# A state-space scan beside a mixture of experts: seven of eight looped tiles' products on GpSimd, and one pair's second layer in another step

## The diff under test

Of eight looped tiles, only tile 7 keeps its product on VectorE. Tiles 0, 2, 4 and 6 get their g rows by DMA, as before; tiles 1, 3 and 5 get them through bank 5 and ScalarE's copies (before: 1 and 5). The two halves of a copied tile stand in two neighbouring steps, instead of two steps apart. Of the second layers, that of step 0 of eight goes into step 7 ahead of it; the output rows of a group are spread over the steps 0, 1, 3 and 5 instead of 1, 3 and 5. The counting functions follow.

```diff
-YPART = {1: (0, 6), 3: (6, 11), 5: (11, 16)}
+BY_DMA, BY_ACT = (0, 2, 4, 6), (1, 3, 5)
+YPART = {0: (0, 2), 1: (2, 7), 3: (7, 12), 5: (12, 16)}
...
         def vector_tile(i):
-            return i < NPRE or i >= LATE or i % 4 == 3
+            return i < NPRE or i >= LATE or i % 8 == 7
...
+        ACT_TILES = [i for i in range(NPRE, LATE) if i % 8 in BY_ACT]
+        DMA_TILES = [i for i in range(NPRE, LATE) if i % 8 in BY_DMA]
...
         def copy_step(i, k):
-            return {(NPRE + 1, 0): 28, (NPRE + 1, 1): 29, (NPRE + 5, 0): 30}.get((i, k), i - 8 + 2 * k)
+            return i - (6 if i % 8 < 5 and i >= NPRE + GRP else 5) + k
...
+        def second_layer_in(it, s):
+
+            i = it * SL + s
+            n = (i + 1 - NPRE) // 2
+            return (pair_in(n - 2), pairs_until(n - 1)) if i % GRP == GRP - 1 or i % 2 == 0 and i % GRP else (None, 0)
...
                     if not beyond(it, c) and g_rows_dma(it, c):
-                        n = by_gpsimd(it, c - 2 * NGS)
                         sp.wait_ge(xs_stored, 16)
-                        if not isinstance(n, int) or it * SL + c - 2 * NGS >= NPRE:
-                            sp.wait_ge(u_pool, n + 3)
+                        if by_dma(it, c) >= NGS:
+                            before = DMA_TILES[by_dma(it, c) - NGS]
+                            sp.wait_ge(u_pool, by_gpsimd(0, before) + 3)
                         load_g(it + c // SL, c % SL)
...
-                    done, middle, taken = ((pair_in(n - k) if moe and s % 2 == 0 else None) for k in (2, 1, 0))
+                    middle, taken = ((pair_in(n - k) if moe and s % 2 == 0 else None) for k in (1, 0))
+                    done, _ = second_layer_in(it, s)
...
                     for k, c in copies(it, s):
                         act.wait_ge(ga_bcast, 2 * by_act(it, c) + k + 1)
-                        if k == 0 and not (isinstance(it, int) and it * SL + c - 8 < NPRE):
-                            act.wait_ge(u_pool, by_gpsimd(it, c - 8) + 3)
-                        nc.scalar.copy(GS[:, act_slot(c), 512 * k:512 * k + 512], ps[:, 5, :]).then_inc(g_copied, 1)
+                        if k == 0 and by_act(it, c) >= 2:
+                            act.wait_ge(u_pool, by_gpsimd(0, ACT_TILES[by_act(it, c) - 2]) + 3)
+                        nc.scalar.copy(GS[:, act_slot(it, c), 512 * k:512 * k + 512], ps[:, 5, :]).then_inc(g_copied, 1)
...
                     if done is not None:
-                        second_layer(done, pairs_until(n - 1))
+                        second_layer(done, copied)
                     if middle is not None:
 
-                        c = s + 3 - s % 4
-                        pe.wait_ge(g_used, 2 * by_vector(it, c) + 1 + s % 4 // 2)
+                        c = s + 7 - s % 8
+                        pe.wait_ge(g_used, 2 * by_vector(it, c) + max(2 - (c - s) // 2, 0))
```

More of the change, by code:

```diff
@@ L286, in vector_tile, with dma_slot, act_slot @@
         def vector_tile(i):
-            return i < NPRE or i >= LATE or i % 4 == 3
+            return i < NPRE or i >= LATE or i % 8 == 7
         def on_gpsimd(it, c):
-            return not vector_tile(it * SL + c) if isinstance(it, int) else c % 4 != 3
+            return not vector_tile(it * SL + c)
         def by_gpsimd(it, c):
-            if isinstance(it, int):
-                return sum(not vector_tile(i) for i in range(it * SL + c))
-            return (it - PRE) * (SL // 4 * 3) + c // 4 * 3 + min(c % 4, 3)
+            return sum(not vector_tile(i) for i in range(it * SL + c))
         def by_vector(it, c):
-            if isinstance(it, int):
-                return sum(vector_tile(i) for i in range(it * SL + c))
-            return NPRE + (it - PRE) * (SL // 4) + c // 4
+            return sum(vector_tile(i) for i in range(it * SL + c))
+        ACT_TILES = [i for i in range(NPRE, LATE) if i % 8 in BY_ACT]
+        DMA_TILES = [i for i in range(NPRE, LATE) if i % 8 in BY_DMA]
         def by_dma(it, c):
-            if isinstance(it, int):
-                return sum(not vector_tile(i) and i % 2 == 0 for i in range(it * SL + c))
-            return (it - PRE) * (SL // 2) + (c + 1) // 2
+            return sum(i < it * SL + c for i in DMA_TILES)
         def by_act(it, c):
[L312 to L320, removed]
+            return sum(i < it * SL + c for i in ACT_TILES)
+        def dma_slot(it, c):
+            return by_dma(it, c) % NGS
+        def act_slot(it, c):
+            return by_act(it, c) % 2
         def g_rows_dma(it, c):
-            return on_gpsimd(it, c) and c % 2 == 0
+            return on_gpsimd(it, c) and c % 8 in BY_DMA
         def g_copy_act(it, c):
-            return on_gpsimd(it, c) and c % 4 == 1
+            return on_gpsimd(it, c) and c % 8 in BY_ACT
         def two_g(it, c):
@@ L346, in copies @@
             return [(k, i - n + s) for i in range(n, n + 10) for k in range(2)
-                    if NPRE <= i < LATE and i % 4 == 1 and copy_step(i, k) == n]
+                    if i in ACT_TILES and copy_step(i, k) == n]
         def spread_out(it):
@@ L478, in load_g @@
                 two_rows = g_d[bass.ds(block_no * CH + 2 * pair, 2), b, :]
-                sp.dma_start(gslot[dma_slot(c)], two_rows.unsqueeze(0).broadcast_to((N, 2, L)))\
-                    .then_inc(s_gs[dma_slot(c)], 16)
+                n = dma_slot(block_no, c)
+                sp.dma_start(gslot[n], two_rows.unsqueeze(0).broadcast_to((N, 2, L))).then_inc(s_gs[n], 16)
             def store_parts(q, kind, split, first, second):
@@ L691, in body @@
                     if not beyond(it, c) and on_gpsimd(it, c):
-                        rows = gslot[dma_slot(c)] if g_rows_dma(it, c) else GS[:, act_slot(c), :]
+                        rows = gslot[dma_slot(it, c)] if g_rows_dma(it, c) else GS[:, act_slot(it, c), :]
                         if g_rows_dma(it, c):
-                            pool.wait_ge(s_gs[dma_slot(c)], (by_dma(it, c) - dma_slot(c)) * 16 // NGS + 16)
+                            pool.wait_ge(s_gs[dma_slot(it, c)], by_dma(it, c) // NGS * 16 + 16)
                         else:
@@ L1395, in body @@
                     n = (it - PRE) * (SL // 2) + i
-                    done, middle, taken = ((pair_in(n - k) if moe and s % 2 == 0 else None) for k in (2, 1, 0))
+                    middle, taken = ((pair_in(n - k) if moe and s % 2 == 0 else None) for k in (1, 0))
+                    done, copied = second_layer_in(it, s)
                     if not beyond(it, s + DLEAD):
```

## The computation

```python
def attn(x, ...):                              # x is the normalised input, (2, 1024, 256), N = 64
    delta, B, C = split(norm(x) @ x_proj_w.T)
    delta = softplus(delta @ dt_proj_w.T + dt_proj_b)
    def step(h, (dt, b, xt, c)):
        h = exp(dt[:, :, None] * A) * h + dt[:, :, None] * b[:, None, :] * xt[:, :, None]
        return h, einsum("bdn,bn->bd", h, c)
    y = scan(step, 0, ...)
    return (y + x * D_param) @ out_proj_w.T

def ffn(x, ...):
    shared = relu2(x @ w_up_shared) @ w_down_shared
    route_w = top-6 of 64 experts, of 4 of 8 groups, weights normalised and times 2.5
    a = relu2(einsum("th,ehi->tei", x, w1_experts)) * route_w
    return shared + einsum("tei,eih->th", a, w2_experts)

out = x + attn(norm(x)) + ffn(norm(x))
```

## Where the time went without the edit

| | |
|---|---|
| time before, median of 3 runs | 1002.79 us (991.62 to 1006.06) |
| the profiled execution's own time | 998.47 us |
| its span in the trace | 996.7 us |
| TensorE matmul, busy | 812.6 us (82%) |
| VectorE, busy | 855.1 us (86%) |
| ScalarE, busy | 589.9 us (59%) |
| GpSimd, busy | 549.8 us (55%) |
| mean granted clock of TensorE | 0.878 |

### Its profile

The page is one execution under the profiler, slowest core; times in us unless marked ns, Lnnn a source line. Parts: engine busy times, 40 slices in busy tenths (PEclk is TensorE's granted clock), DMA queues, the critical chain, the costliest instruction groups (busy, mean ns, idle before and its releaser), DMA issues.

```text
span 996.7 us, 19386 instructions
## 1 busy us (share of the span) xinstructions
PE 812.6 (82%) x6995; PEld 506.3 (51%) x6996; DVE 855.1 (86%) x690; ACT 589.9 (59%) x948; POOL 549.8 (55%) x372
## 2 busy tenths in 40 slices
PE   1967954787467999998999998999999677888987
PEld 1725632144124666665666665666665344444545
DVE  5699699978799999999999999999999966877852
ACT  3672126422245877887787888887887633444441
POOL 5000568664446766675666676667666744445540
PEclk9989886587556998999999999999999877788899
DMA  9649624523347899999899999899999423224323
GB/s 332 212 172 334 228 74 163 191 96 116 115 140 216 284 304 310 278 307 298 263 302 300 295 313 336 272 304 288 297 315 323 144 71 83 70 80 112 88 63 106
DMA packets 175982, 214.18 MB, mean 215 GB/s; under 512 B 49009, under 2 KB 135922, under 8 KB 175666
## 3 DMA queue, kind: packets, MB, share of 16 engines
q1 hardware_dynamic: 166674, 187.78, 59.0%
q0 software_dynamic: 9216, 25.18, 8.1%
HBM read 141.46 MB, written 71.30 MB: 213 GB/s over the span
## 4 chain that ended last, share of the span: by engine, by line
PE 52%; ACT 11%; DVE 10%; issue 6%; another core or an unknown queue 2%; SPq 1%; DMA 1%; DVEq 0%; ACTq 0%
PE ps L1349 20%; PE ps L1360 9%; DVE H L1211 7%; PE ps L1466 6%; PE ps L1419 6%; ACT ps L867 5%; PE ps L1457 4%; PE ps L1427 3%; DVE U L1188 2%; ACT YO L949 1%; ACT GS L928 1%; PE ps L1454 1%; ACT RL L916 1%; PE ps L1270 1%
## 5 line engine op out<-in xcount | busy, mean ns | idle before, releaser
L1211 DVE TENSOR_TENSOR_SCAN H<-ps,U 128x1024 f32<-128x1024 f32 x256 | 581.2, 2283 | 30.5 <-ACT ps L867 26.6
L867 ACT ACTIVATE ps<-ps,Acur 128x1024 f32<-128x1024 f32 x256 | 279.0, 1090 | 213.4 <-PE ps L1360 170.5
L699 POOL TENSOR_TENSOR U<-X,B 128x1024 f32<-128x1024 f32 x94 | 223.5, 2379 | 143.7 <-DVE H L1211 124.1
L1349 PE MATMUL ps<-H,CB 128*32 128x128 f32 x4096 | 250.9, 395 | 5.9 <-issue 5.7
L1360 PE MATMUL ps<-PK,sel 24*128 24x512 bf16 x836 | 156.2, 431 | 107.0 <-DVE H L1211 54.5
L1349 PEld LDWEIGHTS ps<-H,CB 128*32 128x32 f32 x4096 | 138.8, 127 | 94.3 <-issue 43.6
L1360 PEld LDWEIGHTS ps<-PK,sel 24*128 24x128 bf16 x836 | 43.3, 93 | 224.2 <-issue 218.6
L685 POOL DMA_INDIRECT xg_d<-XN,slot x96 | 98.1, 1022 | 72.4 <-issue 29.8
L1188 DVE TENSOR_TENSOR U<-ps,B 128x1024 f32<-128x1024 f32 x69 | 83.3, 1208 | 61.5 <-remote 52.5
L699 POOL TENSOR_TENSOR U<-GS,B 128x1024 f32<-128x1024 f32 x47 | 112.6, 2396 | 30.1 <-DVE H L1211 26.8
L724 POOL DMA_INDIRECT WE<-yg_d,slot x66 | 62.5, 946 | 61.1 <-DVE H L1211 44.4
(11 more groups left out here) (196 smaller groups left out, 789.1 us busy)
## 6 DMA issues: line engine op xcount, KB each, us to landing
X<-g_d SPq DMA_DIRECT2D x94, 512.0 KB, 6.5
WE<-w_exp_dram SPq DMA_DIRECT2D x160, 256.0 KB, 4.3
xg_d<-CB SPq DMA_DIRECT2D x20, 1024.0 KB, 10.5
XG<-xg_d SPq DMA_DIRECT2D x80, 256.0 KB, 5.4
yg_d<-YO SPq DMA_DIRECT2D x80, 256.0 KB, 5.5
PK<-pk_d SPq DMA_DIRECT2D x64, 128.0 KB
pk_d<-H SPq DMA_DIRECT2D x12, 256.0 KB
X<-x_dram SPq DMA_DIRECT2D x4, 512.0 KB, 5.6
```

Of the source, the lines that this page charges most:

```text
L699: nc.gpsimd.tensor_tensor(U[:, c % 4, :], rows, B2[:, b * L:(b + 1) * L], ALU.mult).then_inc(u_pool, 1)
L867: nc.scalar.activation(a_tile(c), a_tile(c), ACT.Exp, scale=Acur[:, b, pair:pair + 1]).then_inc(a_ready, 1)
L1211: V.tensor_tensor_scan(H[:, (s // GRP % 2) * GRP + s % GRP, :], a_tile(s), U[:, s % 4, :], 0.0, ALU.mult, ALU.add).then_inc(scan_done, 1)
L1349: ins = mm(o, CB[:, b, 16 * j + i, :], hb[:, :, :, 16 * j + i], start=(i == 0), stop=(i == 15))
```

## Timing with the edit

The kernel now needs 7.8% more time.

The changed kernel took 1075.68 us (1065.36 to 1079.52, 10 runs); the kernel before, measured beside it, took 998.35 us (988.72 to 1006.06, 10 runs). The ratio is 1.0776, with a 95% interval of 1.0727 to 1.0824: the change is slower by 7.8%, some 77 us. The profiled execution took 1074.04 us with a span of 1072.3 us, and its mean granted clock is 0.844, before 0.878.

The account below looks back on a forecast made before the run. The prediction took TensorE to bound the looped tiles next, at 20.5 us for eight. A gain of up to 24 us less 14 us of waits for copies left 10 us, giving 993 us, between 979 and 1009.

Parts of the forecast that it names:

- the size of the stop: Twice in eight looped tiles TensorE waits for a bank 5 copy, about 0.3 us each, 14 us over the loop.
- TensorE's own time: In the looped tiles TensorE keeps the same number of spreads, so its busy time stays 20.5 us for eight tiles.
- The gain that was counted: In the looped tiles VectorE loses 1.33 us; TensorE bounds next: at most 1.0 us in eight tiles, 24 us over 187.
- GpSimd costs nothing: In the looped tiles GpSimd's added product, one in eight, was counted at nothing, as GpSimd mostly idles waiting for the scan.
- the second layer's move: Moving one pair's second layer to the lightest step should let TensorE use the gain; no size of its own.
- The named danger: Three copies in ScalarE's even steps each delay a decay 0.6 us: 42 us less 24, 1021 us; over 2% slower: 0.10.

## Looking back

### Why the prediction was wrong

The prediction said 993 us, 979 to 1009; the kernel took 1075.68 us, a ratio of 1.0776.

**The main cause.** The six copies of three tiles in eight all leave TensorE through one PSUM bank. In two places of eight tiles a spread into that bank now follows on one that ScalarE has yet to copy out, and TensorE, whose order is fixed, stops: 24.1 us between 420 and 780 us, where the kernel before has no such wait. Behind 20 of these 29 stops its clock was granted at half, and the mean clock in the stretch fell from 0.99 to 0.90. With nothing changed but the place of three spreads in eight tiles, moved from near the front of their steps to the end, the stops for these copies were gone, the clock was at 1.00, and the kernel took 1.014 times the time before: 6.4 of the 7.8 points came back. With the second layer and the output rows in their old steps the same move gave 3.4 points (1.0784 to 1.0442). The Trainium skill, "Perfetto Trace Analysis", Matmuls, says that independent groups of matmuls should rotate through different PSUM banks, so that the evacuation of one overlaps the next; the 24.1 us are what one bank costs here where two spreads meet. That a second bank would cure it was not tried.

**The step that failed: the size of the stop.** The prediction saw the two stops and counted them rightly, twice in eight tiles, but gave each about 0.3 us, 14 us over the loop. The trace has 0.83 us each (24.1 / 29): with 115 scans in the stretch and 187 looped tiles that is 39 us. The prediction set about 0.3 us of TensorE's other work, the spreads of the step sizes, against the copy's 0.600 us. They did not fill the stop: in the place at 599.1 us they ran together with the first spread, three in 0.39 us, and TensorE was then idle for the whole copy, 0.59 us, and the way to ScalarE and back, 0.02 and 0.14 us, 0.76 us in all. In the other place the copy also began 0.2 us late, behind the transposed inputs of a pair, and the stop was 0.94 us.

**The term that was held fixed: TensorE's own time.** The sum left TensorE's busy time for eight tiles at 20.5 us, at a clock of 1.00, before and after. Measured over the 360 us it rose from 20.0 us to 22.6 us with the same matmuls, and fell to 20.1 us once the three spreads had moved; the idle time rose from 1.6 to 2.6 us and fell to 1.9. So most of the loss is busy time, which the prediction put at nothing. An estimated 1.5 to 2.5 us of it is the clock: the two expert layers alone, where no such stop falls, are 1.5 us longer for eight tiles; the rest is in the spreads, some of which now run alone. The Trainium skill, "TensorE: Matmul & The Clock Gate", What's actually happening, says that the throttled state is the default and that activity releases it. The trace agrees as far as it goes: the half clock of 603 and of 617 us each followed a stop for a copy.

**The gain that was counted: about its size, from another source.** The prediction gave TensorE up to 24 us, to be had once VectorE lost a product. One kernel left out the third tile's own g rows, their spreads and copies, and gave GpSimd that tile's product from its neighbour's rows, with the second layer and the output rows in the change's new steps. It took 0.9795 of the time before, some 20 us less. But the new steps alone, with that product still on VectorE, took 0.9845, some 15 us less, and the two intervals overlap. VectorE's freed time turned into a wait for decays (4.1 to 21.0 us in 360 us). So about three quarters of the gain lay in the new steps, and nothing shows that taking the product off VectorE gains anything. Which engine bound the loop then stays open: of 360 us TensorE was busy 338.9 and 336.6 us in the kernel with the product on VectorE and in the one without, VectorE 351.6 and 334.9 us.

**Right: GpSimd costs nothing.** In the kernel without the third tile's own rows GpSimd made seven of eight products, a scan took 2285 ns (2286 before), and no wait of the scan for GpSimd shows among the larger ones.

**Right in direction: the second layer's move.** With the old tiles and the new steps of the second layer and the output rows the kernel took 0.9845 of the time before. In the change this gain did not show: with the new tiles and the old steps it took 1.0784, the same as the change as made. With the three spreads moved it showed again, 1.014 against 1.0442 with the old steps.

**The named danger: a cost of about 3 points, its mechanism open.** The prediction's case for slower was that copies in ScalarE's expert steps put off the decays, 1021 us. The third copied tile, in a schedule of six neighbouring steps, does cost about 3 points even without the early spreads: 1.014 with the spreads moved against 0.9845 with two copied tiles. But with each copy put behind the next decay the kernel took 1.0129, no better: the scan still waited 37.4 us for decays (42.4 with the copy ahead), the copy of the expert outputs and with it TensorE's transposes came late, and 7.9 us of TensorE's stops for copies of g came back. Beside the decay (1.09 us) an even step has 0.59, 0.38, 0.42 and 0.57 us of expert work on ScalarE; with a copy of 0.59 that is 3.6 us in a step of 2.7. That this sum is the reason is argued from the trace and not shown; a schedule with no copy in an even step was not tried with three copied tiles.

So the balance in points of the time before is, in one order: the new steps -1.5, the third copied tile +3.0, the early spreads with the clock that they cost +6.4, in all +7.8 after rounding. In the other order it is the third copied tile +4.4, the early spreads +3.4, the new steps -0.1. So the parts depend on each other. Undoing the third copied tile takes the whole loss away; moving the three spreads alone takes most of it.

### What to carry to other kernels

Where several engines are near their limit, read a rebalancing by the handoffs that it adds to an engine's order, not only by the busy time that it takes off another: freeing VectorE of 31 us (23 tiles x 2 x 0.666 us) was worth about half a per cent here, within the noise. When a buffer has one copy, count the distance in the producer's order between two fills of it, against the consumer's place in its own order; moving three spreads in eight tiles to the end of their steps was worth 6.4 points here, and 3.4 with the second layer in its old steps. And a stop of TensorE can have two prices, the idle time and the clock afterwards: of the 3.3 us that moving the spreads gave back in eight tiles, 0.7 were idle time and an estimated 1.5 to 2.5 the clock.

### What the runs showed of the hardware that was not expected

TensorE's clock fell to half 21 times between 420 and 780 us of the changed kernel, 20 of them within 3 us after the end of a stop for a copy, although no such stop was longer than 1.0 us and TensorE was busy 2.75 of the 3 us before one of the drops. The other 9 of the 29 stops had no such fall behind them. With the three spreads moved TensorE was stopped by ScalarE 61 times in the same stretch, 29.8 us in all and up to 1.4 us at once, and the clock fell once. Idle share alone does not order the kernels either: from 420 to 780 us TensorE was idle 30.6 us with the spreads moved, at a mean clock of 1.00, and 36.7 us after the change, at 0.90, but 46.7 us with the old steps and the new tiles, at 0.93. Why one stop is followed by a drop and another is not stays open.
